# The rounded copy of the second layer's input: a second ScalarE pass in place of VectorE casts

**Trace summary.** One profiled execution on the slowest core, in us unless ns is written; L12 is line 12 of the kernel. 1 busy time (PEld: TensorE's weight loads), 2 busy tenths in 40 slices (PEclk: granted clock), 3 DMA queues, 4 the chain that ended last, 5 costly groups with the idle time before them and its releaser, 6 DMA issues.

```text
span 1825.8 us, 45420 instructions
## 1 busy us (share of the span) xinstructions
PE 1745.5 (96%) x13248; PEld 1630.2 (89%) x13248; DVE 1409.0 (77%) x4397; ACT 999.2 (55%) x2860; POOL 522.4 (29%) x710
## 2 busy tenths in 40 slices
PE   5999999999999999999999999999999999999985
PEld 5998999999999999999999999999999999999973
DVE  4778777778778778778778778778778778778773
ACT  3355655555655565655565555565555565545554
POOL 2222223232223232223232223232223232223212
PEclk8999999999999999999999999999999999999987
DMA  4223232223232223232223232223232223232212
GB/s 145 75 62 87 75 83 61 69 69 89 75 83 60 69 69 89 75 83 59 69 70 89 75 83 59 69 71 89 75 83 57 69 72 89 75 79 60 71 45 70
DMA packets 132123, 136.74 MB, mean 75 GB/s; under 512 B 21632, under 2 KB 119680, under 8 KB 132096
## 3 DMA queue, kind: packets, MB, share of 16 engines
q1 hardware_dynamic: 132096, 136.41, 28.1%
HBM read 48.24 MB, written 12.58 MB: 33 GB/s over the span
## 4 chain that ended last, share of the span: by engine, by line
PE 79%; DVE 9%; issue 4%; ACT 3%; SPq 2%; DMA 1%; DVEq 0%; POOL 0%; POOLq 0%; ACTq 0%
PE psum L332 22%; PE psum L334 20%; PE psum L333 20%; PE psum L361 7%; PE psum L494 4%; PE psum L377 4%; SPq L274 2%; DVE scores_sb L1003 2%; ACT probs_sb L672 1%; DVE u_sb L861 1%; PE psum L451 1%; PE psum L462 1%; PE psum L386 1%; DVE u_sb L847 1%; DVE e_hi_sb L865 1%
## 5 line engine op out<-in xcount | busy, mean ns | idle before, releaser
L672 ACT ACTIVATE probs_sb<-scores_sb,neg_max_sb 128x256 f32<-128x256 f32 x768 | 381.5, 500 | 103.8 <-DVE neg_max_sb L1003 103.8
L1003 DVE CUSTOM_DVE_ANT_0 scores_sb<-psum,amask_sb 128x256 f32<-128x256 f32 x768 | 291.4, 420 | 123.7 <-PE psum L494 105.8
L332 PE MATMUL psum<-act_hi_sb,w_hi_sb 128*128 128x256 f32 x1152 | 338.3, 294 | 13.3 <-DVE w_lo_sb L804 11.8
L334 PE MATMUL psum<-act_hi_sb,w_lo_sb 128*128 128x256 f32 x1152 | 327.4, 284 | 0.0
L333 PE MATMUL psum<-act_lo_sb,w_hi_sb 128*128 128x256 f32 x1152 | 327.3, 284 | 0.0
L332 PEld LDWEIGHTS psum<-act_hi_sb,w_hi_sb 128*128 128x128 f32 x1152 | 222.1, 193 | 26.0 <-issue 26.0
L361 PE MATMUL psum<-ident_sb,probs_sb 128*128 128x128 f32 x1536 | 230.8, 276 | 5.0 <-ACT probs_sb L672 3.5
L593 ACT ACTIVATE probs_t_sb<-psum 128x512 f32<-128x512 f32 x320 | 185.9, 591 | 87.6 <-PE psum L361 79.5
L333 PEld LDWEIGHTS psum<-act_lo_sb,w_hi_sb 128*128 128x128 f32 x1152 | 222.4, 193 | 0.0
L334 PEld LDWEIGHTS psum<-act_hi_sb,w_lo_sb 128*128 128x128 f32 x1152 | 222.0, 193 | 0.0
L361 PEld LDWEIGHTS psum<-ident_sb,probs_sb 128*128 128x128 f32 x1536 | 178.4, 141 | 20.6 <-ACT probs_sb L672 10.6
(11 more groups left out here) (104 smaller groups left out, 4394.9 us busy)
## 6 DMA issues: line engine op xcount, KB each, us to landing
qk_stack_sb<-qk_sb SPq DMA_DIRECT2D x1152, 64.0 KB, 2.0
xt_raw_sb<-xt SPq DMA_DIRECT2D x32, 384.0 KB, 3.5
x_rows_sb<-x SPq DMA_DIRECT2D x32, 384.0 KB, 3.1
out<-o_sb SPq DMA_DIRECT2D x32, 384.0 KB, 2.7
adj_rows_sb<-adj SPq DMA_DIRECT2D x32, 256.0 KB, 2.7
adjt_rows_sb<-adjt SPq DMA_DIRECT2D x32, 256.0 KB, 2.7
scores_sb<-w_gnn SPq DMA_DIRECT2D x3, 576.0 KB, 4.3
probs_sb<-w_gnn SPq DMA_DIRECT2D x3, 576.0 KB, 6.7
```

The costliest lines, as they stand in the source:

```text
L332: nc.tensor.matmul(dst, a_hi, b_hi, start=first, stop=False)
L334: return nc.tensor.matmul(dst, a_lo, b_hi, start=False, stop=last)
L672: last = nc.scalar.activation(probs[:, k % 3, i, :], scores[:, k % 3, i, :], ACT.Exp, bias=neg_max[:, k, i:i + 1], scale=-1.0, accum_out=p ...
L1003: last = nc.vector.tensor_tensor_reduce(out=scores[:, h % 3, i, :], in0=ring("qk", h)[:, i * S:(i + 1) * S], in1=amask[:, i, :], scale=-1. ...
```

**Timings so far.**

| what | value |
|---|---|
| time, median of 3 runs | 1827.85 us (1826.38 to 1828.34) |
| profiled execution: its own time, its span | 1827.64 us, 1825.8 us |
| busy: TensorE, its weight load, VectorE, ScalarE, GpSimd | 96%, 89%, 77%, 55%, 29% |
| chain that ended last: TensorE, VectorE, issue, ScalarE | 79%, 9%, 4%, 3% |
| mean granted TensorE clock | 0.986 |
| L644 relu pass, L911 cast, L914 subtraction: median of one | 0.560, 0.293, 0.417 us (96 of each) |

**Task.**

```python
for l in range(2):                                   # block 1
    u = where(upper triangle, h @ (h @ W_left[l].T).T, h @ (h @ W_right[l].T).T) / sqrt(384)
    delta = exp(u) * adj
    att = delta / (delta.sum(-1) + 1e-10)
    h = relu(layer_norm(att @ (h @ W_lin[l].T + b_lin[l]), ln_a[l], ln_b[l]))
x = layernorm(x + h)
q, k, v = heads(x @ Wq + bq), heads(x @ Wk + bk), heads(x @ Wv + bv)   # block 2
p = softmax(where(adj > 0, q @ k.T / sqrt(32) + beta * adj, -9e15))
out = layernorm(x + p @ v)
```

**Change tried.** The rounded copy `act_hi` is no longer cast by VectorE from `xt_raw`: ScalarE applies the same relu to the same PSUM bank a second time, with `act_hi` as output. ScalarE takes over the wait for `u_filled`, the shared banks are freed by `h_hi` in place of `h_relu`, and VectorE keeps the subtraction alone.

```diff
-    + [("ht", g, 0, "h_relu", 2 + g) for g in range(2)]
+    + [("ht", g, 0, "h_hi", 2 + g) for g in range(2)]
...
                     act.wait_ge(sig["h_lo"], count("h_lo", n, 0))
+                    act.wait_ge(sig["u_filled"], count("u_filled", n, SC))
                     for k in range(DC):
                         act.wait_ge(sig["ht_filled"], count("ht_filled", n, 1 + k // 2))
                         bank, chunks = transposed(shared("ht", k // 2), k // 2)
                         nc.scalar.activation(xt_raw[:, k, :], bank[:, k % 2, :], ACT.Relu,
                                              bias=ln_col[:, 1, k:k + 1], scale=ln_col[:, 0, k:k + 1])\
                             .then_inc(sig["h_relu"], 1)
+                        nc.scalar.activation(act_hi[:, k, :], bank[:, k % 2, :], ACT.Relu,
+                                             bias=ln_col[:, 1, k:k + 1], scale=ln_col[:, 0, k:k + 1])\
+                            .then_inc(sig["h_hi"], 1)
...
-                    dve.wait_ge(sig["u_filled"], count("u_filled", n, SC))
-                    for k in range(DC + 1):
-                        if k < DC:
-                            dve.wait_ge(sig["h_relu"], count("h_relu", n, k + 1))
-                            nc.vector.tensor_copy(act_hi[:, k, :], xt_raw[:, k, :]).then_inc(sig["h_hi"], 1)
-                        if k > 0:
-                            dve.wait_ge(sig["h_hi"], count("h_hi", n, k))
-                            nc.vector.tensor_tensor(act_lo[:, k - 1, :], xt_raw[:, k - 1, :],
-                                                    act_hi[:, k - 1, :].bitcast(F32), ALU.subtract)\
-                                .then_inc(sig["h_lo"], 1)
+                    for k in range(DC):
+                        dve.wait_ge(sig["h_relu"], count("h_relu", n, k + 1))
+                        dve.wait_ge(sig["h_hi"], count("h_hi", n, k + 1))
+                        nc.vector.tensor_tensor(act_lo[:, k, :], xt_raw[:, k, :], act_hi[:, k, :].bitcast(F32),
+                                                ALU.subtract).then_inc(sig["h_lo"], 1)
```

**Estimate beforehand.** TensorE was taken to bound the kernel, so only its new waits count: 32 graphs x 0.82 us = 26 us on 1828 us gave 1854. With some possible slack the prediction took 1853 us, range 1839 to 1858.

**Outcome.** The edit cost 1.5% of the run time.

| | before | after |
|---|---|---|
| time, median of 4 runs each | 1827.12 us | 1854.93 us (1853.15 to 1856.29) |
| ratio after to before, 95% interval | | 1.0151 (1.0138 to 1.0164) |
| profiled execution: its own time, its span | 1827.64 us, 1825.8 us | 1853.84 us, 1852.0 us |
| busy: TensorE, VectorE, ScalarE | 1745.5, 1409.0, 999.2 us | 1756.2, 1393.0, 1043.6 us |
| mean granted TensorE clock | 0.986 | 0.985 |

The change costs 27.8 us, 0.87 us for each of 32 graphs. In the steady state the first relu pass of one graph came 54.86 us after that of the graph before it (909.66 to 964.52); after the change it is 55.70 us (921.21 to 976.91). Each is also the median of the 31 distances from one graph to the next.

A forecast was written before the change was run, and what follows sets the result against it.

The forecast's parts named there:

- What bounds the kernel: Whole kernel: TensorE bounds it, busy 96% of the span and carrying 79% of the chain; only making it wait counts.
- ScalarE's added load is free: Hidden-state stage: ScalarE was idle after its passes until the first head's exponentials, so three added passes as such cost nothing.
- The third chunk 0.82 us late: Hidden-state split: six ScalarE passes in one queue, 0.455 us apart, end the third subtraction near 913.03 instead of 912.21.
- Where TensorE waits: TensorE waits about 0.45 us at the projection's third-chunk matmul; the rest of the 0.82 us comes due at first-head transposes.
- a wait at the projection alone: Alternative if only the projection waits: 32 x 0.45 = 14 us, or 1842 us.
- No slack at the transposes: First head: transposes began only 0.06 us after its exponentials ended, so the head's delay reaches TensorE there.
- The sum: Whole kernel: 32 graphs x 0.82 = 26 us, on 1828 us: 1854; some of the last part may find slack.
- One number was too large: VectorE's queue: three casts of 0.29 us each removed, making VectorE 0.88 us a graph lighter.
- catch the delay up: Attention heads, rival: lighter VectorE is their hidden pace and catches up beyond the delay, near 1822 us; chance faster 0.04.

**Why the prediction was right.**

The main cause: the rounded copy now comes out of ScalarE's queue between the relu passes, so the third chunk of the split was ready 0.81 us later, and with it the first head's maximum, which stands behind it in VectorE's queue. In the graph read, TensorE reached that head's transposes 0.81 us later, and nothing later took it up: the median distance from one graph to the next grew from 54.86 to 55.70 us. The kernel went from 1827.12 to 1854.93 us.

- **What bounds the kernel.** The forecast was that TensorE does, and that only new waits of TensorE count. Its busy time and its waits at the two grown places rose by 24.8 us, of the 26.2 us by which the profiled span grew, and the granted clock was nearly the same (0.986, then 0.985).
- **ScalarE's added load is free.** With the three added passes made behind the relu passes, into a tile that nobody reads, and VectorE's casts kept, the kernel took 1826.91 us against 1827.01. ScalarE was waiting in that stretch anyway.
- **The third chunk 0.82 us late.** The forecast put six passes in one queue, 0.455 us apart, and kept the hand-over of 0.11 us; the trace shows passes 0.45 us apart and 0.81 us. With ScalarE's load left as before, and VectorE held up by a subtraction that nobody reads so that the third chunk came 0.88 us late, the kernel took 1855.85 us. VectorE's waits show what was lost: before, it waited for relu passes 32 times, once in each graph (17.9 us in all), and after for the second pass of all 96 chunks (64.2 us).
- **Where TensorE waits.** Two places were forecast: about 0.45 us at the projection, the rest at the transposes of the first head. The trace shows 0.46 and 0.81 in all. With the projection on time, and only the head and what follows it in VectorE's queue delayed by 0.87 us, the kernel took 1854.87 us, so the head's chain sets the loss and the projection's wait lies within it. With the change and the head's maximum moved ahead of the third subtraction, the projection's wait alone was left, and the kernel took 1841.71 us. The forecast had 1842 for a wait at the projection alone, from 0.45 us a graph. That they agree is partly luck: the third chunk's matmul then came 0.58 us late, and waiting that had been there before took up some 0.16 us.
- **No slack at the transposes.** This was read from exponentials that ended 0.06 us before the transposes began. It holds in the direction that mattered: a head 0.87 us late cost 27.9 us, 0.87 a graph. For a late projection there was slack, about 0.16 us, since TensorE already stood at the transposes for the head. The waits of TensorE's matmuls don't show it, but its weight load for them waited 0.20 us for the exponentials in the graph read.
- **The sum.** 32 graphs by 0.82 us gave 26 us, and 27.8 were measured. The two profiled executions differ by 26.2 us; the 1.6 us by which the medians differ more are not traced to a step. The likeliest time, 1853 us, took something off for slack that wasn't there; the low end of the range, 1839, lay below even the 1842 for the projection's wait alone.
- **One number was too large.** VectorE was called 0.88 us a graph lighter, three casts of 0.29 us. Its busy time fell by 16.0 us, 0.50 a graph, because the records of neighbouring casts and subtractions overlap (a cast of 0.28 us began at 911.26, the subtraction behind it at 911.46). It moved no term of the sum, and VectorE did not catch the delay up.

Moving the casts also traded a short pass for a long one. In VectorE's queue a subtraction followed a cast of 256 columns after 0.20 us (911.26 to 911.46 before the change), and a ScalarE pass took 0.455 us of its queue. The Trainium skill, Perfetto Trace Analysis, section Optimizing Scalar/DVE Operations, says that an operation which either engine can do is faster on VectorE where that has a performance mode for it, and that handing it to ScalarE may make sense where VectorE is saturated. The traces agree with the first half by those two numbers, though the ScalarE pass also reads PSUM and applies scale, shift and relu. The second half's condition was not met: VectorE was busy for 77% of the span and waited 17.9 us in all for the relu passes, ahead of the very casts that were taken from it.

**What to carry to other kernels.**

Before moving work to an idle engine, ask when its last piece comes out, not how much room the engine has: an engine that pipelined with its neighbour loses that when both steps stand in its own queue. Then look at what stands behind the moved step in the next engine's queue; here that was the first attention head, and delaying it by 0.87 us, with the projection on time, cost as much as the change did (27.9 us). Where the order of that queue is free, put the urgent step first; here that gave back about half of the loss (1841.71 us).

**What the runs showed of the hardware.**

A wait of TensorE can be missing from the waits of its matmuls where the record of the matmul ahead covers it: the 0.16 us at the first head's transposes before the change lies in the 0.28 us between 913.94 and 914.22, full of one matmul's record. The weight load's own waits have it. Before the change they were (total us, times, longest us)

```profile
PEld psum L361 <- ACT probs_sb L672: 10.6, 35, 1.5
```

against 3.5 us in 6 waits for the matmuls of the same line.

VectorE's subtraction cost twice as much for each added column as its cast: in the kernel with the dead subtraction ahead of the third chunk 0.418 us for 256 columns and 0.950 for 768 (1.04 ns a column), against 0.293 and 0.554 for the casts of the same sizes before (0.51 ns a column). The Trainium skill, VectorE: DVE Perf Modes, section The perf-mode tier table, has copies of fp32 in SBUF at twice the rate of the two-tensor operations; these four durations agree.
